# A query product in the projection's bank, the residual and the keys' low half at other places, expert weights in pieces, zero rows by SyncE

## The edit

The diff leaves out the declaration of the semaphores and the waits on `w_ready`, which now count to 8. The change moves work between places and engines; the arithmetic stays. The second half's query product (`queries(b, 1)`) is written to `pj` in place of `qb` and issued ahead of the second sum, and ScalarE and VectorE follow. The residual of a block is added at the end of the loop body in which its projection is made, no longer in the next one. In the last block the experts' first half comes before the second reciprocal. In the key stage `keys_low` is moved ahead of the fourth key maximum, TensorE makes a block's first key features before it turns the last maximum of the block before, and the statistics are spread over the steps of the choice. ScalarE's three large weight copies become twelve pieces over the blocks 1 to 12; of GpSimd's six pieces three stay in the loop and three follow it. All eight tiles of zeros after the experts' rows are written by SyncE, as soon as the ends are in the table.

```diff
@@ -351,11 +351,11 @@
                     sp.dma_start(xb[:, k], xv[:, bass.ds(PER * i + k, 1)].rearrange("p o t d -> p (o t) d")).then_inc(x_in[k], 16)
+            sp.wait_ge(starts_ready, 1)
+            for start in starts_of(SYNC, 0, E):
+                sp.dma_start(rows(x_rows, start), two).then_inc(zeroed, 16)
             sp.wait_ge(tab_ready, 1)
-            for start in starts_of(SYNC, 0, E // 2):
-                sp.dma_start(rows(x_rows, start), two).then_inc(zeroed, 16)
-            sp.wait_ge(zeroed, 16 * (E - 1 + E // 2))
-            sp.wait_ge(zeroed_act, 16 * E // 2)
+            sp.wait_ge(zeroed, 16 * (E - 1 + E))
             for q in range(NQ):
                 sp.wait_ge(scattered[q], 16 * K * BT * (NBLK // NQ))
@@ -424,7 +424,7 @@
             def first_layer_low(n):
-                pool.wait_ge(whi_done, 2)
+                pool.wait_ge(whi_done, 2 * n + 2)
                 e = slice(2 * n, 2 * n + 2)
                 nc.gpsimd.tensor_tensor(out=w1_lo[:, e], in0=w1_sb[:, e], in1=w1_hi[:, e], op=ALU.subtract).then_inc(w_ready, 1)
@@ -441,15 +441,16 @@
                 for t in range(BT):
                     dispatch(b, t)
-                if 4 <= b.n < 8:
-                    first_layer_low(b.n - 4)
-                if 8 <= b.n < 10:
-                    biases(b.n - 8)
+                if b.n in (4, 7, 10):
+                    first_layer_low(b.n // 3 - 1)
             z = block_at(0)
...
             rstds(after(z))
             over_blocks(pool, body, 2, NQ + 1, NQ)
+            first_layer_low(3)
+            biases(0)
+            biases(1)
             for n in range(NX):
@@ -530,23 +531,25 @@
                 last.then_inc(kv_taken, 1)
-            def experts_weights(part):
-
-                if part == 0:
+            def first_layer(n):
+
+                e = slice(2 * (n // 2), 2 * (n // 2) + 2)
+                if n == 0:
                     act.wait_ge(w_late, 16 * len(late))
-                    nc.scalar.activation(w1_hi[:], w1_sb[:], ACT.Copy, scale=W_SCALE).then_inc(whi_done, 1)
-                elif part == 1:
-                    act.wait_ge(whi_done, 1)
-                    nc.scalar.activation(w1_sb[:], w1_sb[:], ACT.Copy, scale=W_SCALE).then_inc(whi_done, 1)
+                if n % 2 == 0:
+                    nc.scalar.activation(w1_hi[:, e], w1_sb[:, e], ACT.Copy, scale=W_SCALE).then_inc(whi_done, 1)
                 else:
-                    nc.scalar.activation(b1_sb[:], b1_sb[:], ACT.Copy, scale=W_SCALE)
-                    nc.scalar.activation(w2_sb[:], w2_sb[:], ACT.Copy, scale=1 / W_SCALE).then_inc(w_ready, 1)
+                    act.wait_ge(whi_done, n)
+                    nc.scalar.activation(w1_sb[:, e], w1_sb[:, e], ACT.Copy, scale=W_SCALE).then_inc(whi_done, 1)
+
+            def second_layer(n):
+                e = slice(4 * n, 4 * n + 4)
+                nc.scalar.activation(b1_sb[:, e], b1_sb[:, e], ACT.Copy, scale=W_SCALE)
+                nc.scalar.activation(w2_sb[:, e], w2_sb[:, e], ACT.Copy, scale=1 / W_SCALE).then_inc(w_ready, 1)
             def body(b):
                 nb = after(b)
                 for s in range(BT):
-                    if 2 <= b.n <= 4 and s == BT - 1:
-                        experts_weights(b.n - 2)
                     if s == KV_LAG and (at := step_of(b, s, KV_LAG + 1, BT)) and b.k == 0:
                         batch_sums(at[0].batch)
                     if at := step_of(b, s, TURN_LAG, BT):
@@ -554,6 +557,10 @@
                     if s == KV_LAG and (at := step_of(b, s, KV_LAG + 1, BT)) and b.k == 0:
                         batch_take(at[0].batch)
+                    if s == 0 and 1 <= b.n < 9:
+                        first_layer(b.n - 1)
+                    if s == 0 and 9 <= b.n < 13:
+                        second_layer(b.n - 9)
                     if nb and s == 1:
                         keep_xT(nb)
                     if nb and s == 2:
@@ -563,7 +570,7 @@
             def queries_high(b, a):
                 act.wait_ge(qT_done, NH * b.n + a + 1)
-                src = qb[:, :]
+                src = (qb, pj)[a][:, :]
                 if type(b.n) is int and b.n < 2:
                     src = first_ps[a] if b.n == 0 else second_ps[a]
                 nc.scalar.activation(part_hi[:, a], src, ACT.Identity, scale=low_rows[:, 0:1],
@@ -585,11 +592,6 @@
-            act.wait_ge(tab_ready, 1)
-            for start in starts_of(ACTIVATION, E // 2, E // 2):
-                act.dma_start(rows(x_rows, start), zeros[:].unsqueeze(1).to_broadcast([P, TT, D])).then_inc(zeroed_act, 16)
-
-
             act.wait_ge(routed, 1)
             nc.scalar.activation(scores[:, 1], scores[:, 0], ACT.Exp).then_inc(e2_done, 1)
@@ -627,10 +629,10 @@
                     if i or not (type(b.n) is int and b.n == 0):
                         query_exps(b, i)
+                    if i == 0 and nnb:
+                        queries_high(nnb, 1)
                     if i == 0 and pb:
                         keep_sums(pb, 1)
-                    if i == 0 and nnb:
-                        queries_high(nnb, 1)
                     if i == 3 and nnnb:
                         queries_high(nnnb, 0)
                     if i == 2:
@@ -699,12 +701,17 @@
             def stats(b):
-                dve.wait_ge(x_in[b.k], 16 * b.batch + 16)
-                if not (type(b.n) is int and b.n == 0):
-                    dve.wait_ge(rstd_done, b.n)
                 for t in range(BT):
-                    last = nc.vector.bn_stats(out=stat[:, t], in_=xb[:, b.k, t])
-                last.then_inc(ln_step, 1)
+                    stat_of(b, t)
+
+            def stat_of(b, t):
+                if t == 0:
+                    dve.wait_ge(x_in[b.k], 16 * b.batch + 16)
+                    if b.n:
+                        dve.wait_ge(rstd_done, b.n)
+                ins = nc.vector.bn_stats(out=stat[:, t], in_=xb[:, b.k, t])
+                if t == BT - 1:
+                    ins.then_inc(ln_step, 1)
             def stats_seen(b):
                 dve.wait_ge(ln_step, 2 * b.n + 1)
@@ -847,7 +854,7 @@
                 dve.wait_ge(rank_ready, NBLK)
-                nc.vector.tensor_copy(tab[:, START_AT:START_AT + E], ends)
+                nc.vector.tensor_copy(tab[:, START_AT:START_AT + E], ends).then_inc(starts_ready, 1)
                 ts(cnt[:], lanes_sb[:], float(REGION), ALU.mult, -float(E * REGION), ALU.add)
                 tt(cnt[:], cnt[:], ends, ALU.add)
@@ -905,6 +912,8 @@
                     return
                 for s in range(BT):
+                    if s == 3:
+                        keys_low(nb)
                     key_maximum(b, s)
                     if s == 1:
                         choose(b, 4)
@@ -927,13 +936,11 @@
                         for n in range(6, CHOOSE):
                             choose(b, n)
-                    if s == 2 and nnb:
-                        stats(nnb)
+                            if nnb and n < 6 + BT:
+                                stat_of(nnb, n - 6)
                     if s == 3:
                         if nnb:
                             stats_seen(nnb)
-                        if nb:
-                            keys_low(nb)
                         if nnb:
                             means(nnb)
                         slots(b, 2)
@@ -1090,13 +1097,11 @@
                         if pb:
                             reciprocals(pb, 0)
-                        if ppb:
-                            residual(ppb)
                         if pb:
                             divide(pb, 0)
-                    if i == 1:
                         if nnb:
                             qstack(nnb, 1)
+                    if i == 1:
                         if nb:
                             query_max_high(nb)
                             query_max_low(nb)
@@ -1160,11 +1166,10 @@
             reciprocals(end, 0)
             divide(end, 0)
-            residual(before(end))
+            scores_of(end)
+            first_expert(end)
             reciprocals(end, 1)
             divide(end, 1)
-            scores_of(end)
-            first_expert(end)
             second_expert(end)
             residual(end)
@@ -1280,15 +1285,13 @@
                 nb = after(b)
                 for s in range(BT):
-                    if s:
-                        key_features(b, s)
+                    key_features(b, s)
                     if s == 2 and not nb:
                         rank_in_block(b)
...
                         shift(*at)
                     if s == 0:
-                        key_features(b, s)
                         values(b, 1)
                     if nb and s == 1:
                         turn_x(nb)
@@ -1331,12 +1334,13 @@
                 second = type(b.n) is int and b.n == 1
                 if a == 1 and not second:
-                    pe.wait_ge(qst_ready, NH * b.n + 1)
-                elif a == 0 and not (type(b.n) is int and b.n == 0):
```

(23 more changed lines are left out.)

## What the kernel has to compute

```python
# x: 8 x 1024 x 128, float32.  out = x + attention(xn) + experts(xn), xn = layernorm(x)
def favor_features(data, proj):                 # H = 16 heads of 8, M = 64 features
    dn = data / math.sqrt(8)
    comb = einsum('bhnd,md->bhnm', dn, proj) - 0.5 * sum(dn * dn, -1)
    comb = comb - max(comb, axis=-1)
    return exp(comb) / math.sqrt(64) + 1e-6
q, k, v = heads(xn @ qkv_w.T + qkv_b)
q_p, k_p = favor_features(q, pm), favor_features(k, pm)
kv = einsum('bhnm,bhnv->bhmv', k_p, v)
out = einsum('bhnm,bhmv->bhnv', q_p, kv) / (einsum('bhnm,bhm->bhn', q_p, sum(k_p, 2)) + 1e-6)
attention = merge(out) @ proj_w.T + proj_b
# experts: E = 8, hidden 256, the two with the highest softmax(xn @ Wg), their two weights scaled to sum 1
experts = sum over the two of score * (relu(xn @ W1[e] + b1[e]) @ W2[e] + b2[e])
```

## Baseline

| | before |
|---|---|
| median of 3 runs | 610.39 us (606.35 to 613.48) |
| profiled execution, its own time | 606.99 us |
| its span | 605.2 us |
| TensorE busy | 513.1 us (85%) |
| VectorE busy | 468.3 us (77%) |
| ScalarE busy | 318.6 us (53%) |
| GpSimd busy | 276.8 us (46%) |
| 180 to 210 us (key stage): TensorE, VectorE, ScalarE, GpSimd busy | 24.85, 26.52, 17.15, 20.59 us |
| 270 to 370 us (expert stage): the same | 98.97, 71.79, 47.67, 0.00 us |
| 385 to 590 us (query stage): the same | 187.40, 158.59, 125.56, 119.62 us |
| `row_if_chosen`, VectorE's small product in `slots`, 16 of them: shortest, median, longest | 214, 216, 1894 ns |
| one of ScalarE's weight copies (`experts_weights`), at 54.85, 69.45 and 83.88 us | 1.90 us each |
| VectorE's `keys_low` of the blocks 11 and 15 begins at | 171.45 and 224.3 us |
| TensorE's first query features of two blocks that follow each other begin at | 452.61 and 465.56 us |

### Profiler output for the unedited kernel

One profiled execution on the slowest core, in us unless ns is written; L12 is line 12 of the kernel. 1 busy time (PEld: TensorE's weight loads), 2 busy tenths in 40 slices (PEclk: granted clock), 3 DMA queues, 4 the chain that ended last, 5 costly groups with the idle time before them and its releaser, 6 DMA issues.

```text
span 605.2 us, 14228 instructions
## 1 busy us (share of the span) xinstructions
PE 513.1 (85%) x4784; PEld 298.4 (49%) x4784; DVE 468.3 (77%) x1344; ACT 318.6 (53%) x534; POOL 276.8 (46%) x315
## 2 busy tenths in 40 slices
PE   2887877787887886499999999979989999989994
PEld 1343433433343442378999999723434443434432
DVE  6697889898988979467777777658788878788864
ACT  1356565645555563234444454446556656656662
POOL 1066667777777667100000000074666556666563
PEclk9999999989899998779999999999999999999998
DMA  8411111122111111335555555321332222333242
GB/s 240 146 53 55 53 56 55 58 65 67 54 57 62 41 37 53 106 92 136 151 150 153 150 151 150 99 80 35 91 98 79 75 71 80 93 96 79 76 109 66
DMA packets 79620, 54.72 MB, mean 90 GB/s; under 512 B 8896, under 2 KB 74944, under 8 KB 79296
## 3 DMA queue, kind: packets, MB, share of 16 engines
q1 hardware_dynamic: 69264, 36.04, 21.4%
q0 software_dynamic: 8192, 16.79, 9.5%
q10 hardware_dynamic: 2096, 0.99, 0.6%
HBM read 29.94 MB, written 23.86 MB: 89 GB/s over the span
## 4 chain that ended last, share of the span: by engine, by line
PE 63%; DVE 17%; issue 7%; ACT 7%; POOL 3%; DMA 1%; ACTq 0%; DVEq 0%; POOLq 0%; SPq 0%
PE bank L1472 10%; PE pair L1216 6%; PE pair L1206 6%; PE pair L1364 5%; PE bank L1339 5%; PE bank L1375 4%; DVE mx L752 4%; PE bank L1240 3%; PE pair L1229 3%; PE bank L1187 3%; POOL v_space L472 3%; PE pair L1453 3%; ACT e_space L515 2%; ACT mxT L509 2%; DVE xn L727 2%
## 5 line engine op out<-in xcount | busy, mean ns | idle before, releaser
L472 POOL DMA_INDIRECT v_space<-y_rows,slot x128 | 122.4, 956 | 42.9 <-issue 39.2
L423 POOL DMA_INDIRECT x_rows<-xn,slot x128 | 124.8, 975 | 37.0 <-issue 37.0
L989 DVE TENSOR_REDUCE mx<-pair 128x16 f32<-128x1024 f32 x64 | 78.1, 1223 | 40.0 <-PE pair L1206 40.0
L752 DVE TENSOR_REDUCE mx<-pair 128x16 f32<-128x1024 f32 x64 | 78.0, 1220 | 27.4 <-PE pair L1216 27.3
L605 ACT ACTIVATE e_space<-pair 128x1024 f32<-128x1024 f32 x64 | 65.5, 1024 | 48.1 <-PE pair L1364 46.4
L459 POOL COPY slot<-y_slots 128x8 uint32<-128x8 uint32 x16 | 3.0, 188 | 183.7 <-DMA y_rows<-y_tile 148.3
L515 ACT ACTIVATE e_space<-pair 128x1024 f32<-128x1024 f32 x64 | 65.7, 1026 | 32.1 <-PE pair L1229 32.1
L1472 PE MATMUL bank<-w_sb,hid 128*128 x568 | 76.1, 278 | 0.0
L1472 PEld LDWEIGHTS bank<-w_sb,hid 128*128 128x128 f32 x568 | 69.9, 194 | 1.7 <-issue 0.5
L658 ACT ACTIVATE xt_hi<-pair 128x256 f16<-128x256 f32 x71 | 27.2, 383 | 66.6 <-PE pair L1453 66.6
L1216 PE MATMUL pair<-key_hi,stack 64*128 64x512 f16 x256 | 52.0, 402 | 1.7 <-ACT e_space L515 0.8
(11 more groups left out here) (157 smaller groups left out, 1089.8 us busy)
## 6 DMA issues: line engine op xcount, KB each, us to landing
x_tile<-x_rows SPq DMA_DIRECT2D x71, 128.0 KB, 2.4
y_rows<-y_tile SPq DMA_DIRECT2D x71, 128.0 KB, 1.9
xb<-in_x SPq DMA_DIRECT2D x16, 256.0 KB
x_back<-in_x SPq DMA_DIRECT2D x16, 256.0 KB
out<-res SPq DMA_DIRECT2D x16, 256.0 KB, 2.5
w_sb<-in_w SPq DMA_DIRECT2D x2, 1024.0 KB, 6.9
x_rows<-xn,slot POOLq DMA_INDIRECT x128, 2.2
v_space<-y_rows,slot POOLq DMA_INDIRECT x128
```

Of the source, the lines that this page charges most:

```text
L423: pool.indirect_dma_start(x_rows[:, :], bass.IndirectOffsetOnAxis(ap=slot[:, b.q, r * BT + t:r * BT + t + 1], axis=0), xn[:, b.q, t], None ...
L472: pool.indirect_dma_start(y_got[:, b.k, n], None, y_rows[:, :], bass.IndirectOffsetOnAxis(ap=slot[:, b.q, n:n + 1], axis=0)).then_inc(gath ...
L752: nc.vector.tensor_reduce(out=mx[:, t], in_=dp[t % 2][:, :].rearrange("p (h m) -> p h m", h=H), axis=AX.X, op=ALU.max, negate=True).then_i ...
L989: nc.vector.tensor_reduce(out=mx[:, t], in_=src[:, :].rearrange("p (h m) -> p h m", h=H), axis=AX.X, op=ALU.max, negate=True).then_inc(qmx ...
```

## On the chip

New time over old: 0.9454, so faster.

The changed kernel takes 576.44 us (median of 4 runs, 574.06 to 578.72) where the kernel before takes 609.44 us (median of 4, 606.35 to 613.48). The ratio is 0.9454, with a 95% interval of 0.9384 to 0.9525. The profiled execution has a span of 572.0 us where before it had 605.2 us: 33.2 us less. The forecast was 587 us with a range of 577 to 600 us, so the direction is right and the size is too small.

A forecast was written before the change was run, and what follows sets the result against it. VectorE was taken to set the key stage's pace, and TensorE to be busy 187.4 of 205 us in the query stage. Terms 10.5 + 3 + 2 + 8.5 + 4 - 2 = 26 us, taken as 23, gave 587 us, range 577 to 600.

The forecast's parts named there:

- six terms: Savings over the kernel: key order 10.5 us, GpSimd pieces 3, ScalarE copies 2, query stage 8.5, hand-over 4, end minus 2.
- the query loop's two waits: Query stage: TensorE's waits, 9.6 us for the query stack and 2.8 us before the second query product, close; 8.5 us saved.
- The key loop's order: Key stage: VectorE's 0.75 us wait for next-block features goes, with part of shorter waits; 0.7 us in 15 blocks, 10.5 us.
- The weights in pieces: Key stage: three GpSimd loop pieces instead of six save about 3 us; cutting ScalarE's three 1.90 us copies saves 2 us.
- The hand-over: Between key and expert stages: SyncE writes zero rows early, the last scatter sets the load; 4 us saved.
- The end: Last block: VectorE waits for the last gathers before the second reciprocal; division, turn and projection follow in series, 2 us lost.
- The cut from 26 to 23 us: Whole kernel: the summed saving of 26 us was taken as 23 us because the terms overlap in one pipeline.
- The forecast rival: Query loop: late residual stalls second query product 2.5 us in 15 blocks, costing 37 us, about 622 us; slower chance 0.02.

## Review

### Why the prediction was right in direction and too small

The prediction took 26 us as a sum of six terms, cut it to 23 us because "the terms overlap in one pipeline", and gave 587 us. Measured were 576.44 us and a ratio of 0.9454. Two steps failed most: the query loop's two waits were booked with 8.5 us where the stage gave 13.1 us, and the sum was cut by 3 us where the stages' gains add. **The main cause of the outcome is that in each of the two loops a wait on a chain over three engines was taken out of every round.** In the query loop the second query product, in the projection's bank and issued a step sooner, takes a block from 12.95 to 12.07 us. In the key loop, with the next block's features made ahead of the turn of the last maximum, the stage is 11.1 us shorter. With the query product alone put back a query block took 12.95 us and the kernel 0.9733 of the time before; with the keys' order alone put back the key stage ended, with the experts' starts in the table, at 228.2 us in place of 217.1 us and the kernel took 0.9643.

- **The key loop's order: right in size, 11.1 us against 10.5, less so in its working.** It took 0.7 us a block from VectorE's wait at the turn from block to block (from the last key maximum of one to the first of the next), and called the waits within a block shorter. In the kernel before they were the longer ones: 16.0 us ahead of the fourth key maxima, 10.0 us at the turns. With the order put back VectorE waited 6.7 us at the turns and 23.5 us ahead of the fourth maxima; with the change it waits 4.3 us at the turns and, where the fourth maximum's wait was, 14.0 us for the keys' low half. So VectorE's low half moved into time in which it had been idle, and the turn, with the features made sooner, fell from 2.24 us to about 1.4 us, 12.5 us in all. Both orders are needed: with only TensorE's features put back, 9.3 of the 11.1 us were lost.
- **The weights in pieces: 4.2 us against 5.** With the large pieces back, the experts' starts came 4.2 us later: 2.3 us over the blocks with ScalarE's copies (forecast 2), 1.9 us over those with GpSimd's pieces (forecast 3). A ScalarE copy of 1.90 us made TensorE wait 1.02 us for the turned maximum. On GpSimd's side the mechanism was right: in the changed kernel VectorE's small product was 1.38 us long beside a GpSimd piece of 1.18 us that began 0.1 us after it by the records, and has a median of 0.22 us. The Trainium skill (SBUF — State Buffer, "SBUF: two separate sides") says that VectorE operations with two SBUF inputs and GpSimd ones that read SBUF lock a shared port pair for the whole instruction. The trace agrees with the waiting: 91.61 plus 1.38 is 0.1 us after GpSimd's end at 92.89 us. The same section of the Trainium skill gives the pair to whichever starts first; by the records VectorE did, 0.1 us ahead, and it waited all the same. GpSimd's recorded spans are rough, so the records don't settle which was first.
- **The query loop: the step that failed most, 13.1 us against 8.5.** It put 12.4 us on TensorE's two waits, for the query stack and ahead of the second query product, and booked only 8.5, since VectorE "will be late in some other place". It wasn't. The block lost 0.65 and 0.23 us of TensorE's waiting, all of it: 0.87 us in each of twelve blocks is 10.4 us, and the entry (1.8 us) and the first block (0.9 us) gave the rest of the 13.1 us. How much of the entry's 1.8 us is the change's is less sure: the changed query stage took 11.6 us there in four kernels and 12.8 us in one (granted clock 0.89), the old order 13.4 us at a granted clock of 1.00 and 15.9 us, twice, at 0.79. VectorE had room: it was busy 158.6 of 205 us before. With only the residual moved and the query product in its old bank and place the block stayed at 12.95 us, so the product's chain, ScalarE's high part, VectorE's stack and the features that need it, was the cause. Bank and place were not taken apart, nor was the product moved without the residual.
- **The hand-over: right about what held the tiles, 5.5 us against 4, with a lucky part.** Half of the tiles of zeros were issued by ScalarE only when its key-stage work was done, at 248.98 us, and the load waited for the last of them. With that put back the hand-over took 24.1 us in place of 18.0 us. In five other kernels with all zero rows written by SyncE it took 18.9 to 20.0 us, 3.6 to 4.7 us less than before: TensorE's granted clock was 1.00 in the changed kernel from 226.5 to 235.2 us and 0.66 to 0.83 in these in the last 10 to 11 us before their first tile. That the last scatter sets the load fits (it ended at 229.31 us, the load began at 231.59 us). But the load no longer sets the first tile: it began 1.3 us after the data had landed, in the other five 2 to 3.7 us after, behind the first query maximum.
- **The expert stage: not in the sum, 1.6 us, and not shown to be the change's.** In the kernel before, TensorE ran at the lower level into the first tiles: between 240 and 260 us its granted clock was 0.76, and from 260 to 270 us 0.80. After the change it was 0.83 from 220 to 240 us and 1.00 from 240 us on, by which time the tiles had run for 5 us. But the same expert stage behind the same kind of hand-over, without a wait for data, took 132.4 to 134.5 us in six kernels, the changed one and five with a part undone, and 134.1 us in the kernel before; the 134.5 us had a granted clock of 0.69 in the first 10 us.
- **The end: right mechanism, 3.4 us lost against 2.** The last block's first expert sum now waits for the last gathers, until 562.68 us, ahead of the second reciprocal. Division, turn and projection then follow in series. TensorE had been idle for 5.73 us by then: its turn took 1.12 us and its projection 2.08 us where they took 0.66 and 1.16 us before. These 1.4 us are what the term is short. With the old order put back the end took 11.8 us again, in place of 15.2 us. The Trainium skill (TensorE: Matmul & The Clock Gate, "What's actually happening") says that the array's clock has two levels, 1.2 and 2.4 GHz, and falls when TensorE has been idle. The trace agrees: the granted clock is 0.62 from 556.4 us to the end.
- **The cut from 26 to 23 us was the last error.** The five stretches lie one behind the other, each with its own last wait, so their gains add: 16.3 + 5.5 + 1.6 + 13.1 - 3.4 = 33.1 us, which is the difference of the spans but for rounding. Without the cut and with the two waits taken whole, the sum would have been 30 us. The range, down to 577 us, missed the median by 0.6 us.
- **The forecast rival, a late residual that stalls the query product, didn't happen.** In the steady loop the residual is done at 454.84 us and the product begins at 456.02 us, behind other work of TensorE. Its 622 us were counted from the uncut sum of 26 us; from 587 us it would have been 624 us.

The parts don't add exactly. The key stage gained 16.3 us and its two parts, undone one at a time, give 15.3 us; about 2.3 us more of the first block came, in the profiled execution of the kernel before, from TensorE's slower start (last section), so the two parts overlap by 1.3 us or more, as that execution's granted clock was also only 0.91 from 60 to 75 us and 0.94 from 120 to 180 us. With that start, the hand-over's lucky part (0.9 to 2.0 us) and the expert stage's 1.6 us, some 5 us of the spans' 33 us are within what executions of the same instructions differed by. Whether the change has a share in them stays open: the mean granted clock was 0.959 to 0.975 in fifteen executions of the kernel before and 0.978 to 0.984 in four of the changed one. The ratio's interval is 0.9384 to 0.9525.

### What to carry to other kernels

Where a loop has the same wait in each round and the other engines have room in that block, count the wait whole; look for who would be late, with a number, before taking anything off. When a product has to wait for another one to leave its bank, a bank that stands idle at that time can save the whole wait for that chain: 0.87 us of a block of 12.95 us here. Work of a busy engine that has slack belongs where that engine waits anyway, not into the turn from one round to the next: the keys' low half cost nothing where VectorE had waited for features. An instruction that waits for late data (the last gathers) mustn't stand ahead of a chain over other engines that needs nothing of it: with the old order there the end took 11.8 us in place of 15.2 us.

### What the runs showed of the hardware that had not been expected

TensorE's speed at the start differs between executions of the same work. The key features of the first block, a pair of 64x512 products, took 0.61 to 0.66 us at 22.80 us in the kernel before and in the run with the zero rows and the end put back, and 0.39 us at 22.57 us in the changed kernel; in one run (the whole query stage put back, which starts alike) they took 0.39 us already at 16.32 us. From the keys' low half of block 0 to that of block 1 it was 15.51 us before, and 13.24 us with the keys' order put back, where the products had become short by 22.39 us: 2.3 us less. The changed kernel took 10.90 us there, and with the zero rows and the end put back, which act later, 12.86 us: 2.0 us between two executions of the same instructions. The granted clock reads 1.00 from 16 to 20 us in all of these, so the clock's column doesn't tell the products of 0.6 us from those of 0.39 us; their own length does. The window of the kernel before:

```profile
16.00:20.00 4.00, 3.68 (x16) 1.53 (x16) 2.78 (x9) 0.00 (x0) 0.00 (x0) 1.00 1.05 344
```

Its key features are 0.61 to 0.64 us long in this window.
